# Transposing the FFN gates by a DMA instead of by TensorE and ScalarE, in a four-block token mixer

**Profiler page.** One profiled execution on the slowest core, in us unless ns is written; L12 is line 12 of the kernel. 1 busy time (PEld: TensorE's weight loads), 2 busy tenths in 40 slices (PEclk: granted clock), 3 DMA queues, 4 the chain that ended last, 5 costly groups with the idle time before them and its releaser, 6 DMA issues.

```text
span 1069.2 us, 19190 instructions
## 1 busy us (share of the span) xinstructions
PE 1007.3 (94%) x7290; PEld 726.0 (68%) x7290; DVE 895.8 (84%) x1680; ACT 582.7 (54%) x1432; POOL 865.7 (81%) x1006
## 2 busy tenths in 40 slices
PE   4788999999999999999999999999999999999876
PEld 3544576676867777676767777776777767575664
DVE  5769898878989798888989798988989798997962
ACT  4564536455564647565564647565574645545323
POOL 3746978888998989898898989898898976897833
PEclk9699999999999999999999999999999999999988
DMA  7000000000010000000000000000000000000000
GB/s 265 5 20 21 1 2 21 21 21 21 1 40 2 21 21 21 21 21 21 1 24 18 21 21 21 21 20 21 2 21 21 21 21 1 21 1 2 20 20 20
DMA packets 20101, 24.12 MB, mean 23 GB/s; under 512 B 1726, under 2 KB 18731, under 8 KB 19883
## 3 DMA queue, kind: packets, MB, share of 16 engines
q1 hardware_dynamic: 20010, 22.91, 6.4%
HBM read 14.52 MB, written 8.39 MB: 21 GB/s over the span
## 4 chain that ended last, share of the span: by engine, by line
PE 80%; DVE 9%; ACT 4%; POOL 3%; DMA 1%; issue 1%; SPq 1%; POOLq 0%; DVEq 0%
PE qkv_ps L384 34%; PE acc L461 14%; PE tp L453 10%; PE acc L436 7%; PE acc L408 5%; PE tp L393 5%; DVE QK L2713 3%; PE tp L418 2%; DVE SC L2720 2%; DMA X<-in_x 1%; PE tp L400 1%; PE acc L444 1%; PE acc L468 1%; ACT junk_rows L1210 1%; SPq L298 1%
## 5 line engine op out<-in xcount | busy, mean ns | idle before, releaser
L2003 POOL TENSOR_TENSOR PV<-V,PR 128x1536 f32<-128x1536 f32 x124 | 341.7, 2763 | 19.4 <-DVE PR L2737 19.3
L2713 DVE TENSOR_TENSOR QK<-K,qkv_ps 128x1536 f32<-128x1536 f32 x128 | 220.5, 1744 | 30.1 <-PE qkv_ps L384 29.9
L2720 DVE TENSOR_REDUCE SC<-QK 128x24 f32<-128x1536 f32 x128 | 221.3, 1741 | 0.3
L2011 POOL TENSOR_TENSOR PV<-PV 128x512 f32<-128x512 f32 x124 | 157.1, 1274 | 2.3
L384 PE MATMUL qkv_ps<-W_HI,DHI 128*128 128x512 f16 x384 | 145.8, 380 | 2.8 <-ACT V L1224 2.0
L384 PE MATMUL qkv_ps<-W_LO,DHI 128*128 128x512 f16 x384 | 145.8, 380 | 0.0
L384 PE MATMUL qkv_ps<-W_HI,DLO 128*128 128x512 f16 x384 | 145.6, 379 | 0.0
L461 PE MATMUL acc<-W_OUT_HI,OT_HI 128*128 128x256 f16 x512 | 139.6, 273 | 0.1
L461 PE MATMUL acc<-W_OUT_LO,OT_HI 128*128 128x256 f16 x512 | 139.6, 273 | 0.0
L461 PE MATMUL acc<-W_OUT_HI,OT_LO 128*128 128x256 f16 x512 | 139.6, 273 | 0.0
L453 PE MATMUL tp<-identity,PV 128*128 128x128 f32 x1040 | 134.9, 276 | 1.9 <-DVE rest L2652 1.2
(11 more groups left out here) (151 smaller groups left out, 2256.8 us busy)
## 6 DMA issues: line engine op xcount, KB each, us to landing
X<-in_x SPq DMA_DIRECT2D x15, 512.0 KB, 3.6
out_x<-X SPq DMA_DIRECT2D x15, 512.0 KB, 3.0
PV<-in_w_qkvT SPq DMA_DIRECT2D x3, 1024.0 KB, 11.7
FFN<-in_w_v SPq DMA_DIRECT2D x1, 1024.0 KB, 5.2
V<-in_w_outT SPq DMA_DIRECT2D x1, 768.0 KB, 6.7
X<-in_x SPq DMA_DIRECT2D x2, 256.0 KB, 3.1
out_x<-X SPq DMA_DIRECT2D x2, 256.0 KB, 2.1
W_FFN<-in_w_ffnT SPq DMA_DIRECT2D x1, 335.0 KB, 3.5
```

Of the source, the lines that this page charges most:

```text
L2003: pool.tensor_tensor(PV[:, i, :, :].rearrange("p j (g d) -> p j g d", g=HH), V[h][:, :, :].rearrange("p j (g d) -> p j g d", g=HH), PR[h][ ...
L2011: pool.tensor_tensor(PV[:, i, 1, :], PV[:, i, 1, :], PV[:, i, 2, :], ALU.add).then_inc(pv_added[h], 1)
L2713: dve.tensor_tensor(QK[i % 2][:, :, :], K[h][:, :, :], qkv_ps[QKV_BANK[g]][:, None, :].broadcast_to([P, NKEY, FH]), ALU.mult).then_inc(qkv ...
L2720: summed[i % 2] = mark(dve.tensor_reduce(SC[h][:, i, 1:4, :], QK[i % 2][:, :, :].rearrange("p j (g d) -> p j g d", g=HH), AX.X, ALU.add))
```

**Old kernel.**

- time, median of 3: 1071.43 us
- profiled execution: its own time, its span: 1071.0 us, 1069.2 us
- busy, share of span: TensorE, VectorE, GpSimd, ScalarE: 94%, 84%, 81%, 54%
- chain of waits: TensorE, VectorE, ScalarE, GpSimd, DMA: 80%, 9%, 4%, 3%, 1%
- TensorE busy in 0 to 60, 60 to 120 us: 36.80, 50.17 us
- TensorE busy in 120 to 500, 500 to 940 us: 374.49 of 380, 437.78 of 440 us
- TensorE busy in 940 to 1000, 1000 to 1069.2 us: 58.52 of 60, 49.58 of 69.2 us
- granted TensorE clock in these six stretches: 0.83, 0.94, 1.00, 1.00, 1.00, 0.89
- ScalarE's copies of the gates (34), in all: 19.2 us busy

**Computes.**

```python
x = x + attn_a(layernorm(x))   # decaying linear attention along the sequence: a scan, RMS norm, @ o_w.T
x = x + ffn(layernorm(x))
x = x + attn_b(layernorm(x))   # q, k, v by a 256 -> 3072 matmul; softmax over the 4 sequences, per token and head
x = x + ffn(layernorm(x))      # same weights as the first FFN
```

```python
base = x @ W.T                                      # 256 -> 256
proj = l2norm(x @ Wp.T + bp)                        # 256 -> 64
lw = softmax(proj @ l2norm(sim) * scale)            # 4 experts of ranks 1, 2, 4, 8
ret = where(arange(4) == argmax(lw), lw, 0)
res = sum_e ret[e] * ((x @ Wd_e.T) @ Wu_e.T)        # 15 ranks in all
out = base + res
```

**Patch.** The gates are transposed by a DMA that SyncE issues, from `hg3` in SBUF to `hgT` in SBUF, and the matmuls against the identity and the copies by ScalarE are gone. `hg3`, `hgT` and `W_UP` are padded from 96 to 128 rows or columns. `hgT` is still one buffer for both FFNs; the DMA of the first and of the last block goes in two halves. All engines' orders are written anew, and the slots that are written out before the loop are one more. Which PSUM bank each group of q, k and v uses is changed too, and several semaphores of the set-up of the weights are merged into one for each engine.

```diff
-        W_UP = sb("W_UP", [3 * UP, D], F16)
-        identity16 = sb("identity16", [P, P], F16)
+        W_UP = sb("W_UP", [P, D], F16)
...
-        hgT = sb("hgT", [3 * UP, S * P], F16)
-        hg3 = [sb(f"hg3_{k}", [P, S, 3, UP], F16) for k in range(2)]
+        hgT = sb("hgT", [P, S, P], F16)
+        hg3 = [sb(f"hg3_{k}", [P, S, P // UP, UP], F16) for k in range(2)]
...
-        hgT_done = [sem(f"hgT_done{k}") for k in range(2)]
-        hgT_kept = [sem(f"hgT_kept{k}") for k in range(2)]
+        hgT_done = [[sem(f"hgT_done{k}_{a}") for a in range(2)] for k in range(2)]
...
-        QKV_BANK = (0, 0, 1, 0, 2, 1, 2, 1, 2, 0, 2, 1, 0, 0, 1, 0, 1, 2, 1, 2)
+        QKV_BANK = (2, 1, 0, 2, 0, 1, 0, 1, 1, 2, 1, 2, 0, 0, 1, 2, 0, 0, 1, 2)
-        FIRST_SLOT, END_SLOT = 5, NB - 1
+        FIRST_SLOT, END_SLOT = 6, NB - 1
...
+            def transpose_gates(k, a=0, z=S):
+                sp.dma_start_transpose(hgT[:, a:z, :], hg3[k][:, a:z, :, :].rearrange("p s a r -> p (s a r)")
+                                       ).then_inc(hgT_done[k][a // 2], 16)
...
             def slot(t):
+                b = t - 5
+                sp.wait_ge(hg_ready[1], b + 1)
+                transpose_gates(1)
+                b = t - 2
+                sp.wait_ge(hg_ready[0], b + 2)
+                transpose_gates(0)
+                b = t - 5
+                sp.wait_ge(ffn_added[1], b + 1)
+                store(b)
                 b = t
                 sp.wait_ge(res_scaled, b)
                 load(b)
-                b = t - 4
-                sp.wait_ge(ffn_added[1], b + 1)
-                store(b)
...
+                sp.wait_ge(hg_ready[1], 16)
+                transpose_gates(1, 0, 2)
                 sp.wait_ge(ffn_added[1], 16)
                 store(15, 0, 2)
+                sp.wait_ge(hg_ready[1], 17)
+                transpose_gates(1, 2, 4)
                 sp.wait_ge(ffn_added[1], 17)
                 store(15, 2, 4)
...
-            def gate_T(k, a=0, z=S):
-                for s in range(a, z):
-                    mm = pe.matmul(tp[0:3 * UP, a // 2, (s - a) * P:(s - a + 1) * P],
-                                   hg3[k][:, s, :, :].rearrange("p a r -> p (a r)"), identity16[:, :],
-                                   start=True, stop=True)
-                mm.then_inc(hgT_done[k], 1)
...
             def up(k, a=0, z=S):
 
                 for s in range(a, z):
-                    mm = pe.matmul(acc[:, s, :], hgT[:, s * P:(s + 1) * P], W_UP[:, :],
+                    mm = pe.matmul(acc[:, s, :], hgT[:, s, :], W_UP[:, :],
                                    start=False, stop=True, skip_group_check=True)
                 mm.then_inc(ffn_done[k], 1)
...
-            def keep_gT(k, a=0, z=S):
-                act.activation(hgT[:, a * P:z * P], tp[0:3 * UP, a // 2, 0:(z - a) * P], ACT.Copy).then_inc(hgT_kept[k], 1)
```

More of the change, by code:

```diff
@@ L40, in token_mixer_stack @@
     NB = T // P
-    assert S == 4 and x.shape[2] == D and NB > 5
+    assert S == 4 and x.shape[2] == D and NB > 6
     ctx = ExitStack()
@@ L554, in first_slots @@
-                gate_T(0)
-                pe.wait_ge(hgT_kept[0], 3)
+                qkv_group(0, 3)
+                pe.wait_ge(qkv_kept[8], 1)
+                qkv_group(0, 10)
+                pe.wait_ge(qkv_kept[4], 1)
+                qkv_group(0, 6)
+                pe.wait_ge(qkv_kept[10], 1)
+                qkv_group(0, 18)
+                pe.wait_ge(qkv_kept[3], 1)
+                qkv_group(0, 11)
+                base(0)
+                transposes(XN, ln_T[0])
+                pe.wait_ge(qkv_kept[11], 1)
@@ new lines, in first_slots @@
+                transposes(XN, ln_T[0])
+                pe.wait_ge(ffn_added[0], 6)
+                out_project(0)
+                out_project(1)
+                pe.wait_ge(scanned, 7)
+                o_transposes(1, 3)
+                out_project(2)
+                pe.wait_ge(oT_kept[1], 12)
+                transposes(XN, ln_T[2])
+                out_project(3)
+            def slot(t):
+                b = t - 3
+                pe.wait_ge(pv_added[0], NSTEP * b + 1)
+                pe.wait_ge(xlT_ready, b + 3)
+                o_transposes(0, 0)
+                qkv_group(b, 13)
+                qkv_group(b, 14)
+                pe.wait_ge(qkv_kept[15], b + 1)
+                qkv_group(b, 19)
+                b = t - 1
+                pe.wait_ge(squares_summed, b + 2)
+                pe.wait_ge(oT_kept[0], NSTEP * b - 7)
+                sum_squares()
+                b = t - 3
+                pe.wait_ge(qkv_kept[13], b + 1)
+                qkv_group(b, 17)
+                pe.wait_ge(qkv_kept[14], b + 1)
+                qkv_group(b, 18)
+                b = t - 4
+                pe.wait_ge(ln_rows[3], b + 1)
+                pe.wait_ge(ms_ready, b + 5)
+                transposes(XN3, ln_T[3])
+                b = t - 1
+                project()
+                b = t - 4
+                pe.wait_ge(xT_ready[1], b + 1)
+                rest(1)
+                b = t - 2
+                pe.wait_ge(dl_ready, b + 2)
+                pe.wait_ge(qkv_kept[19], b)
+                qkv_group(b, 0)
+                b = t - 3
+                pe.wait_ge(rest_kept[1], b)
+                o_transposes(0, 1)
+                b = t - 2
+                pe.wait_ge(qkv_kept[17], b)
+                qkv_group(b, 2)
+                b = t - 3
+                pe.wait_ge(pv_added[0], NSTEP * b + 3)
+                o_transposes(0, 2)
+                b = t - 2
+                qkv_group(b, 1)
+                b = t - 3
+                pe.wait_ge(pv_added[0], NSTEP * b + 4)
+                pe.wait_ge(oT_kept[0], NSTEP * b + 2)
+                o_transposes(0, 3)
+                pe.wait_ge(pv_added[1], NSTEP * b + 1)
+                pe.wait_ge(oT_kept[0], NSTEP * b + 3)
+                o_transposes(1, 0)
+                b = t - 2
+                qkv_group(b, 3)
+                pe.wait_ge(qkv_kept[2], b + 1)
+                qkv_group(b, 4)
+                pe.wait_ge(qkv_kept[1], b + 1)
+                qkv_group(b, 7)
+                b = t - 1
+                pe.wait_ge(ln_rows[1], b + 2)
+                pe.wait_ge(oT_kept[1], NSTEP * b - 7)
+                transposes(XN, ln_T[1])
+                b = t - 2
+                pe.wait_ge(qkv_kept[3], b + 1)
+                qkv_group(b, 11)
+                b = t - 4
+                base(1)
+                b = t - 1
+                pe.wait_ge(xT_ready[0], b + 2)
+                rest(0)
+                b = t - 2
+                qkv_group(b, 6)
+                b = t - 4
+                pe.wait_ge(hgT_done[1][0], 16 * b + 16)
+                up(1)
+                b = t - 2
+                qkv_group(b, 5)
+                pe.wait_ge(qkv_kept[11], b + 1)
+                qkv_group(b, 9)
+                pe.wait_ge(qkv_kept[6], b + 1)
+                qkv_group(b, 12)
+                b = t - 3
+                pe.wait_ge(pv_added[1], NSTEP * b + 2)
+                o_transposes(1, 1)
+                b = t - 2
+                pe.wait_ge(qkv_kept[5], b + 1)
+                qkv_group(b, 8)
+                pe.wait_ge(qkv_kept[9], b + 1)
+                qkv_group(b, 15)
+                pe.wait_ge(ffn_added[1], b - 1)
+                value_of_key_0()
+                pe.wait_ge(qkv_kept[12], b + 1)
+                qkv_group(b, 16)
+                b = t - 3
+                pe.wait_ge(pv_added[1], NSTEP * b + 3)
+                o_transposes(1, 2)
@@ new lines, in last_slots @@
+                pe.wait_ge(qkv_kept[14], 13)
+                qkv_group(12, 18)
+                pe.wait_ge(ln_rows[3], 12)
+                pe.wait_ge(ms_ready, 16)
+                transposes(XN3, ln_T[3])
+                qkv_group(12, 17)
+                pe.wait_ge(dl_ready, 15)
+                pe.wait_ge(qkv_kept[18], 13)
+                qkv_group(13, 1)
+                pe.wait_ge(xT_ready[1], 12)
+                rest(1)
+                pe.wait_ge(qkv_kept[19], 13)
+                qkv_group(13, 0)
@@ new lines, in last_slots @@
+                pe.wait_ge(qkv_kept[17], 13)
+                qkv_group(13, 2)
+                pe.wait_ge(rest_kept[1], 12)
+                o_transposes(0, 1)
+                pe.wait_ge(qkv_kept[1], 14)
+                qkv_group(13, 7)
+                pe.wait_ge(pv_added[0], 51)
+                o_transposes(0, 2)
+                pe.wait_ge(xl_ready, 15)
+                pe.wait_ge(qkv_kept[2], 14)
+                qkv_group(13, 4)
+                pe.wait_ge(qkv_kept[0], 14)
+                qkv_group(13, 3)
@@ new lines, in last_slots @@
+                pe.wait_ge(pv_added[1], 49)
+                pe.wait_ge(oT_kept[0], 51)
+                o_transposes(1, 0)
+                qkv_group(13, 8)
+                o_transposes(0, 3)
+                base(1)
+                pe.wait_ge(qkv_kept[3], 14)
+                qkv_group(13, 11)
+                qkv_group(13, 6)
```

(367 more changed lines are left out.)

2018 lines of the change are left out of this document (908 added, 1110 removed).

**Predicted.** The prediction took TensorE to bound the steady part. It summed 6.6 us saved there and about 2 us added at the end to -4.6 us, from 1071.4 to about 1066.8 us, range 1059 to 1076.

**Outcome.** The edit hardly moved the run time (-0.31%).

| | before | after |
|---|---|---|
| time, median of 20 runs each | 1071.49 us (1069.19 to 1072.78) | 1067.65 us (1064.15 to 1070.94) |
| ratio, 95% interval | | 0.9969 (0.996 to 0.9977) |
| profiled execution: time, span | 1071.0, 1069.2 us | 1069.72, 1067.9 us |
| steady slot (from one store of `X3` to the next) | 60.51 us | 61.46 us |
| TensorE busy in that slot | 60.51 us | 60.49 us |

The kernel is faster by 3.8 us, but its steady slot is longer by 0.95 us. The profiled execution of after is one of its longer ones, so the two traces differ by 1.3 us only.

A forecast was written before the change was run, and what follows sets the result against it.

The forecast's parts named there:

- Four matmuls of 0.22 us go from TensorE's chain at each of 34 places: Gates' transpose on TensorE: removing its four matmuls sheds 30 x 0.22 = 6.6 us in the steady slots.
- 30 steady places: Places in the steady slots, of 34 in all, where TensorE was to shed 0.22 us each, 6.6 us together.
- The product with 128 rows instead of 96: TensorE's product with the gates, its weights padded from 96 to 128 rows: taken to cost nothing.
- The start has idle time and may move by 1 or 2 us: Start of the kernel: plenty of idle time, may move 1 or 2 us either way with the new order.
- The DMA lands after 2.5 to 4 us: Transposing DMA of 128 KB: taken to land in 2.5 to 4 us, against 1.9 to 2.2 for plain transfers.
- The way to the other side that was named: Late DMA landing: TensorE stands 0.6 us at each of 30 steady places, adding 18 us, 1085 us; slower given 0.22.
- About 2 us more at the end: Last gates to their product on TensorE: nothing covers the DMA, 0.83 us becomes about 3, about 2 us added.

**Why the prediction was right in its sum and wrong in its main term.**

The forecast was 1066.8 us, 4.6 us faster, as 6.6 us saved in the steady slots less 2 us at the end; measured were 1067.65 us and 3.8 us. A slot is the time from one store of a block to the next; the kernel runs some ten equal ones. The total was right by luck: the steady slots grew, and two terms of some 18 us each, which the forecast did not have, nearly cancel.

- **Four matmuls of 0.22 us go from TensorE's chain at each of 34 places: the price was right, the gain did not come where it was put.** With the transposes taken out of the old orders, and with them the low-rank part of the result, the slot fell from 60.51 to 60.11 us and the kernel by 6.3 us. (The forecast's "30 steady places" was loose: ten slots with two places each give 4.0 of these 6.3 us, and the rest lies before and behind them. The product with 128 rows instead of 96 took 0.44 us as before.) But the changed kernel's slot is 61.46 us, 0.95 us longer than before. This is the step that failed: it took the work of TensorE for the length of the slot, although the orders of all engines were new.
- **What took it back is a collision of VectorE with GpSimd.** In the new order a multiply of 128x4 numbers, the mean of the second FFN's layer norm, falls into a 2.76 us product of GpSimd, takes 1.97 us and ends with that product; before it took 0.47 us and ended with a 1.28 us one. The delay goes on through the layer norm to TensorE, which waits for its rows 0.5 us in each slot and for VectorE another 0.5 us. With this multiply, in the layer norms of both FFNs, written in the changed kernel as a product with constants that lie in PSUM, and nothing else changed, it took 0.16 us, the slot 59.94 us, and the kernel 1050.04 us. So the collision costs 1.52 us a slot, and 17.6 us in all. 59.94 is also what follows from the forecast for the slot (60.51 - 0.44 = 60.07) and a little less: without the collision the DMA and the new order do what they should.
- **The start has idle time and may move by 1 or 2 us: mis-sized.** I counted TensorE's matmuls, apart from the transposes of the gates, at the time that each kind takes undisturbed. By 120 us TensorE has done 6.7 us more of this work than before. Most of it comes from the order and not from the DMA: with the DMA in the old orders TensorE was 2.2 us behind at 120 us, with no transposes of the gates in the old orders 1.3 us ahead, and with the new orders without any DMA it had done 77.1 us of work there, against 75.2 with it. The clock explains little of it: from 60 to 120 us, where most of the 6.7 us arise, the granted clock was 0.94 before and 0.96 after, and 0.02 of 60 us is 1.2 us. Among the waits that went is one of 4.6 us for ScalarE's copy of `W_VO`. Which change of the order, of the PSUM banks or of the semaphores of the set-up brings how much was not tried.
- **The DMA lands after 2.5 to 4 us: nearly right.** It lands after 2.4 us, just under the lower edge. The Trainium skill, page "DMA: Bandwidth & Descriptors", section "Rules for kernel authors", advises to issue a DMA early and wait for it late; the two orders show it. In the old one, where one product follows the gates by about 2 us, TensorE waited 0.59 us there and 0.28 us at the other place in each slot. The kernel took 1083.43 us: 12.4 more than before, and 18.7 more than the old orders without any transposes. In the new one the two products come 4.9 and 7.4 us after their gates, and TensorE doesn't wait for the DMA in any steady slot. The way to the other side that was named, a late DMA at each steady place for 18 us, is thus real, and it is the order that avoids it.
- **About 2 us more at the end: near.** From the last gates to their product it is 2.37 us instead of 0.83, so 1.54 us more. The sum had nothing for the DMA at the start, where TensorE waits 4.0 us for the first one. Start and end together: without the DMAs the changed kernel took 1063.95 us, 3.7 less, with the slot unchanged at 61.46 us.

The main cause, in one line: the new orders gain about 18 us beside the transposes, the collision that they bring takes 17.6 us back, and what is left is near the forecast's own two terms as measured, 6.3 us for the transposes less 3.7 us for the DMA.

The 18 us are a remainder and were not measured by a run of their own. Against the 1071.02 us of the kernel before in the experiments the changed kernel is 3.4 us faster. If the parts simply add up, 3.4 = 6.3 - 3.7 - 17.6 + 18.4. The traces show where they arise in part. With the collision taken away TensorE was 7.3 us of work ahead of the kernel before at 120 us and 15.1 at 860 us, and the trace ended 22.0 us earlier; with the old orders without transposes it was 1.3 and 5.8 us ahead and ended 6.1 us earlier.

What stays open: the two traces differ by 1.3 us and the medians by 3.8; runs of the changed kernel spread over 6.8 us (before over 3.6). The shortest of them had the highest mean granted clock (1064.15 us at 0.987) and the longest one of the lower ones (1070.94 us at 0.981); whether the clock moved the time or followed it is not shown.

**What to carry to other kernels.**

When an order is written anew, measure the length of one slot before and after, from one store to the next: here the total said "0.3% faster" and hid a slot 1.6% longer, with 17.6 us to be had for one edit. Look for a small VectorE operation whose duration varies between its places and compare its end with the end of GpSimd's operation beside it. And a step that moves from TensorE to a DMA has to be given its landing time in the order; put into the old order it cost 12 us instead of saving 6.

**What the runs showed of the hardware.**

A transposing DMA of 128x512 float16 numbers from SBUF to SBUF held SyncE's sequencer for 1.19 us, three times as long as a plain 512 KB transfer (0.38 us), and landed in 2.4 us; with 256 columns it took 1.17 us of the sequencer, so the half is not cheaper there. A 512 KB store that came right behind it took 0.58 us to issue instead of 0.38.

VectorE's multiply of an SBUF operand by a number waited for GpSimd's longer operations to end (0.40, 0.47 and 1.97 us in the steady slots), while the multiply of an SBUF operand by one in PSUM, and that of a PSUM operand by a number, ran beside them in 0.16 us. In the old orders the same SBUF multiply stood in each slot once beside a power of 128x4 numbers on GpSimd (1.03 us) that had begun 0.01 to 0.04 us earlier; there it took 0.18 to 0.20 us and did not wait for its end, and why is not shown.
